# Stores of attended rows and finished pixels moved from the scalar engine's queue to the sync engine's in the columns stage, with a third buffer for attended rows

## The chip, the cores and the metric

The kernel runs on one core of a Trainium2 chip. The metric is the device time of one execution in microseconds (us). The core has five engines that run their own instruction lists and meet at semaphores: TensorE (PE, matmuls into PSUM), VectorE (DVE), ScalarE (ACT), GpSimd (POOL) and SyncE (SP). SP computes nothing here: it only waits and issues DMAs. ACT computes and, in this kernel, issues DMAs as well. A DMA is issued by an engine's instruction, which stands in that engine's list and waits its turn like any other; the transfer then runs by itself and raises a semaphore when it has landed.

## What is computed

The input `x` has 8 images of 256 channels and 160 x 160 pixels, float32.

```
q, k, val = prelu(bn(conv1x1(feature, q_w))), the same with k_w, with v_w      # 256 -> 32 channels
qr = q.transpose(0, 3, 2, 1).reshape(B * W, H, IC)
kr = k.transpose(0, 3, 1, 2).reshape(B * W, IC, H)
att = softmax(matmul(qr, kr), axis=-1)                                         # per column of an image
for w, g, b, m, var, d in (d1, 1), (d2, 3), (d3, 5):                           # dilated 3x3 convolutions
    t = relu(bn(dconv(val, w, d)))
    branches.append(matmul(att, t.transpose(0, 3, 1, 2).reshape(B * W, H, IC)))
res = concatenate(branches, axis=0).reshape(B, W, H, 3 * IC).transpose(0, 3, 2, 1)
out = prelu(bn(conv1x1(res, o_w)) + feature)
```

The concatenation runs over the batch axis and is then read as 96 channels, so the rows attended for an image are scattered over the projections of several images. That is why attended rows go through a DRAM tensor, `attended`, and are read back in another shape.

## The kernel before

Each image b passes through two stages. The **rows stage** (`rows_to_qkvt`) reads x in 16 steps s, forms q, k and v, and convolves v. The **columns stage** (`columns`) walks over 40 units u, each of four image columns: scores, softmax, transposition of the probabilities, and the product with the convolved values ("attend"), which lands in PSUM (`pv_ps`). DVE's `normalise` divides it by the denominator into `obuf`, and three DMAs (`ATT_DMAS`, one for each branch) store `obuf` to `attended`.

There are two kinds of columns stage. In the first `LEAD` = 3 images a unit is attention alone. From the fourth image on (`k` is not None, five images) a unit also finishes four rows of an earlier image's output, called chunk v = u: load 240 KB of attended rows (`zt`) and 640 KB of x (`xbuf`), transpose (`turn_z`), copy (`keep_zc`), project (`project`), add x (`residual`, three DVE instructions into `zbuf`), take the negative part on ACT (`negative_part`, into `rbuf`), finish on DVE (`prelu_out`), and store 640 KB of `zbuf` to `out`. Below, the first kind is called a lead stage and the second a mixed stage. After the eighth image a **tail** projects the three images that are left; the change doesn't touch its loop.

The order of work on each engine is written by hand. In a unit u of a mixed stage it is:

- PE: `turn_z(u)`, `scores(u+1)`, `project(u)`, `attend(u-1)`, `turn_prob(u)`.
- DVE: `keep_last_tile(u-1)`, `row_max(u+1)`, `prelu_out(u-1)`, `residual(u)`, `turn_rest(u)`, `normalise(u-1)`.
- ACT: `keep_first_tiles(u-1)`, `keep_zc(u)`, `negative_part(u-1)`, `exponentials(u+1)`, `store_out(u-1)`, `store_attended(u-2)`.
- SP: `load_for_proj(v)`: wait for `zt_turned`, load `zt`, wait for `z_added`, load `xbuf`. In the last units it also loads the first steps of the next image's x into columns of `t_main` that are free by then (`early_rows`, two DMAs of 800 KB for each of four steps).

`zbuf`, `xbuf` and `obuf` have two buffers each. DVE's `residual(u)` waits (L751) until the store of chunk u-2 has landed, as both use `zbuf[u % 2]`; `normalise(u)` waits (L741) until the store of unit u-2 has landed, as both use `obuf[u % 2]`. `obuf` shares its memory with `v_img` of the rows stage, so the first v instruction of an image (L684) waits until all attended rows of the image before are stored. Many semaphores get a credit at the start (`CREDIT`), so that the first wait of a ring passes: `z_done` and `o_kept` have 1, `z_out` has 16. With it, `act.wait_ge(z_done, k * NCH + v + 2)` means that chunk v is finished.

Of the kernel before, what the change touches and what calls it, by code (L numbers as in the profile page):

```python
# [12 lines left out]
B, C, H, W = 8, 256, 160, 160  # L13
# [41 lines left out]
COL_D, COL_O = 3, 6  # L55
assert NCH == WG and NCH % RING == 0 and BLK == NQ == G + 1
# [35 lines left out]
def build(nc, x, wq, wk, wv, wd1, wd2, wd3, wo, bn_row, bn_col, alpha, out):  # L92
# [8 lines left out]
    with ExitStack() as ctx:  # L101
# [42 lines left out]
        with ExitStack() as columns_stage:  # L144
# [5 lines left out]
            obuf = sb("obuf", [128, 2, ND, NQ * IC], columns_stage)  # L150
# [6 lines left out]
        def carve(img, parts, at, count, n):  # L157
# [57 lines left out]
        att_out = [sem(f"att_out{m}") for m in (0, 1)]  # L215
# [31 lines left out]
                  att_out[0]: 16, att_out[1]: 16, z_out[0]: 16, z_out[1]: 16,  # L247
# [5 lines left out]
        def _(sp):  # L253
# [46 lines left out]
            def load_for_proj(k, v, m):  # L300
# [7 lines left out]

                sp.wait_ge(z_added, (k * NCH + v) * 3 + 3)
                sp.dma_start(xbuf[:, m], x_rows[target, :, :, v * (R * W):(v + 1) * (R * W)]).then_inc(xb_in[m], 16)  # L310

            def attended_stored(images):
                for m in (0, 1):
                    sp.wait_ge(att_out[m], images * (NH * ATT_DMAS * 16) + 16)
                sp.sem_inc(waited, 1)

            def columns_stage_loads(b, k, prefetch=True):
# [304 lines left out]
        def _(dve):  # L622
# [45 lines left out]
            def keep_qkv(b, s):  # L668
                for n in range(3):
# [11 lines left out]
                    else:  # L681
                        if s == 0:
                            for i in (0, 1):
                                dve.wait_ge(att_out[i], b * (NH * ATT_DMAS * 16) + 16)  # L684
# [50 lines left out]
            def normalise(b, U, i, m):  # L735
# [5 lines left out]
                dve.wait_ge(att_out[m], (b * NH + i) * (ATT_DMAS * 16) + 16)  # L741
                dve.tensor_tensor(obuf[:, m].rearrange("p r (q c) -> p q r c", q=NQ),  # L742
# [20 lines left out]
            def columns(b, k=None):  # L763
                row_max(b * NCH, 0)
                for u in range(WG):
# [11 lines left out]
                    if u > 0:  # L777
                        normalise(b, U - 1, (u - 1) // 2, 1 - m)
# [3 lines left out]
                normalise(b, b * NCH + (WG - 1), NH - 1, 1)  # L782
# [39 lines left out]
        def _(act):  # L822
# [48 lines left out]
            def store_attended(b, u, m):  # L871
                act.wait_ge(o_kept, b * NCH + u + 2)
                for r in range(ND):
                    rows = bass.AP(
                        tensor=att.tensor,
                        offset=att.offset + b * (W * H * IC) + u * (H * IC) + r * (B * W * H * IC),
                        ap=[[WG * H * IC, G], [NQ * IC, IC], [1, NQ * IC]])
                    act.dma_start(rows, obuf[:, m, r]).then_inc(att_out[m], 16)  # L878

            def store_out(k, v, m):  # L880
                act.wait_ge(z_done, k * NCH + v + 2)
                act.dma_start(out_rows[(3 * k) % B, :, :, v * (R * W):(v + 1) * (R * W)], zbuf[:, m]).then_inc(z_out[m], 16)

# [20 lines left out]
            def columns(b, k=None):  # L904
                exponentials(b * NCH, 0)
                for u in range(WG):
# [16 lines left out]
                store_attended(b, WG - 2, 0)  # L923
                store_attended(b, WG - 1, 1)
                if k is not None:
                    store_out(k, NCH - 1, 1)
# [44 lines left out]
            for m in (0, 1):  # L971
                act.wait_ge(z_out[m], (B - LEAD) * NH * 16 + 16)
                act.wait_ge(att_out[m], B * NH * ATT_DMAS * 16 + 16)
# [31 lines left out]
```

## Time and profile before

| | us |
|---|---|
| median of 3 runs | 4142.52 |
| lowest and highest | 4137.09, 4157.9 |
| the profiled execution, its own time | 4131.93 |
| its span | 4129.9 |

The span is read in stages. The three lead stages follow rows stages within the first 1120 us; the five mixed stages each lie behind a rows stage between some 1300 and 3585 us; the tail takes the rest. Over the span PE is busy 90%, its weight loads 69%, DVE 55%, ACT 41%, POOL 19%. These shares are means over stages with different limits, so the rows below are taken from single stages, and where a unit repeats, from single units.

### The profile page before, as it was taken

The page shows a single profiled execution, that of the slowest core. Times are in us where ns is not written, and L with a number is a line of the kernel's source. Part 1 is how long each engine was busy: PE and PEld are TensorE (multiplying, and loading weights), DVE is VectorE, ACT ScalarE, POOL GpSimd, SP SyncE. Part 2 cuts the span into 40 slices and gives each one's busy share as a digit, 9 for nine tenths or more (in the row PEclk, how much of TensorE's full clock was granted, in tenths as well). Part 3 has the DMA queues.
Part 4 walks back from the last instruction along what each step waited for, and adds up shares of the span by engine and source line. Part 5 has one row for each costly group of instructions (what it writes and reads, how often), then busy time and mean ns, then how long its engine had stood idle before and what let it go on. Part 6 is the DMA issues. An engine that isn't in the chain of part 4 may idle for free.

```text
span 4129.9 us, 168538 instructions
## 1 busy us (share of the span) xinstructions
PE 3714.8 (90%) x70112; PEld 2835.7 (69%) x70112; DVE 2267.1 (55%) x4084; ACT 1704.7 (41%) x3365; POOL 776.1 (19%) x669
## 2 busy tenths in 40 slices
PE   7998999899899998999989998999989999878887
PEld 3686578468747885578855887568875688655555
DVE  5154335425443775347752576526764277587878
ACT  3253335325333553235532454424543255344444
POOL 0062035005301331023300233003320033100000
PEclk9999999999999999999999999999999999897878
DMA  8124323611533777447773578616785177799999
GB/s 271 39 60 153 130 59 109 209 40 51 162 130 115 255 254 236 137 144 256 261 247 101 169 255 287 236 39 222 252 275 198 52 251 255 232 374 324 375 318 357
DMA packets 571360, 814.45 MB, mean 197 GB/s; under 512 B 67872, under 2 KB 406784, under 8 KB 570624
## 3 DMA queue, kind: packets, MB, share of 16 engines
q1 hardware_dynamic: 356864, 515.44, 38.5%
q10 hardware_dynamic: 213760, 288.39, 20.1%
q8 instruction: 560, 9.18, 0.9%
q14 instruction: 176, 1.44, 0.1%
HBM read 499.65 MB, written 288.36 MB: 191 GB/s over the span
## 4 chain that ended last, share of the span: by engine, by line
PE 45%; DMA 18%; ACTq 11%; DVE 11%; ACT 7%; issue 7%; POOL 0%; SPq 0%; DVEq 0%; POOLq 0%
DMA attended<-obuf 11%; PE lo L484 10%; PE hi L484 10%; ACTq L878 9%; PE hi L451 7%; DVE zbuf L760 6%; PE hi L455 4%; PE lo L514 4%; DMA out<-t_main 4%; PE hi L618 4%; ACT rbuf L902 3%; DMA xa<-x 3%; PE hi L539 3%; ACT zc L896 2%; PE hi L543 2%
## 5 line engine op out<-in xcount | busy, mean ns | idle before, releaser
L564 PE MATMUL hi<-zc,wout 97*128 97x256 f32 (+1 forms) x2400 | 501.3, 360 | 87.5 <-ACT zc L896 85.9
L889 ACT ACTIVATE prob<-lo,nmax 128x160 f32<-128x160 f32 x1600 | 488.0, 400 | 175.1 <-DVE nmax L721 174.8
L869 ACT ACTIVATE probT<-lo 128x512 f32<-128x512 f32 x320 | 191.2, 597 | 856.1 <-PE lo L527 528.2
L564 PEld LDWEIGHTS hi<-zc,wout 97*128 97x128 f32 x2400 | 420.5, 195 | 175.3 <-ACT zc L896 130.6
L514 PE MATMUL lo<-k_img,qdiag 128*128 128x160 f32 x3200 | 508.1, 307 | 29.0 <-POOL qdiag L392 25.0
L392 POOL TENSOR_TENSOR qdiag<-q_img,signed_quarter 128x640 f32<-128x640 f32 x320 | 511.7, 1600 | 8.0 <-PE lo L514 7.9
L402 POOL TENSOR_TENSOR t_apart<-t_rest,quarter 128x388 f32<-128x388 f32 x320 | 267.5, 836 | 1198.3 <-PE hi L543 1198.3
L514 PEld LDWEIGHTS lo<-k_img,qdiag 128*128 128x128 f32 x3200 | 454.3, 194 | 37.7 <-issue 31.6
L484 PE MATMUL hi<-v_img,wconv 32*32 32x320 f32 (+7 forms) x13824 | 413.7, 503 | 27.3 <-issue 26.9
L618 PE MATMUL hi<-k_img,wout 96*128 96x320 f32 x960 | 352.7, 520 | 94.3 <-ACT k_img L938 83.3
L742 DVE TENSOR_TENSOR obuf<-hi,rden 128x480 f32<-128x480 f32 x320 | 210.5, 658 | 410.7 <-DMA attended<-obuf 398.8
L484 PE MATMUL lo<-v_img,wconv 32*32 32x480 f32 (+5 forms) x13824 | 412.2, 505 | 25.2 <-issue 24.2
L837 ACT ACTIVATE leak<-hi,leakbias,alphas 128x400 f32<-128x400 f32 (+1 forms) x384 | 272.2, 712 | 350.6 <-DVE k_img L676 130.3
L539 PE MATMUL hi<-t_apart,pcol 128*32 128x97 f32 x12800 | 342.3, 254 | 62.0 <-DVE probT L733 44.9
L721 DVE TENSOR_REDUCE nmax<-lo 128x3 f32<-128x480 f32 (+1 forms) x640 | 337.0, 567 | 85.6 <-PE lo L514 85.4
L484 PEld LDWEIGHTS hi<-v_img,wconv 32*32 32x32 f32 x13824 | 283.7, 103 | 141.7 <-issue 84.8
L484 PEld LDWEIGHTS lo<-v_img,wconv 32*32 32x32 f32 x13824 | 279.1, 103 | 147.3 <-issue 92.2
L451 PE MATMUL hi<-xa,wqkv 128*32 128x400 f32 x3072 | 307.8, 519 | 55.0 <-issue 22.2
L760 DVE SCALAR_TENSOR_TENSOR zbuf<-rbuf,unleak,zbuf 128x1280 f32<-128x1280 f32 x200 | 309.9, 1550 | 81.8 <-ACT rbuf L902 80.6
L539 PEld LDWEIGHTS hi<-t_apart,pcol 128*32 128x32 f32 x12800 | 272.6, 112 | 109.2 <-issue 83.4
L618 PEld LDWEIGHTS hi<-k_img,wout 96*128 96x128 f32 x960 | 204.0, 223 | 193.9 <-DVE t_main L799 94.0
L543 PE MATMUL hi<-t_main,probT 128*32 128x97 f32 x12800 | 334.2, 250 | 0.0
(75 smaller groups left out, 4256.0 us busy)
## 6 DMA issues: line engine op xcount, KB each, us to landing
xa<-x SPq DMA_DIRECT2D x192, 800.0 KB, 7.6
xbuf<-x SPq DMA_DIRECT2D x200, 640.0 KB, 6.4
out<-zbuf ACTq DMA_DIRECT2D x200, 640.0 KB, 4.9
attended<-obuf ACTq DMA_DIRECT2D x960, 80.0 KB
t_main<-x SPq DMA_DIRECT2D x120, 640.0 KB, 9.7
out<-t_main ACTq DMA_DIRECT2D x120, 640.0 KB, 7.7
t_main<-x SPq DMA_DIRECT2D x64, 800.0 KB, 11.3
zt<-attended SPq DMA_DIRECT2D x200, 240.0 KB, 6.1
```

The lines of the kernel that those rows point to most:

```text
L392: pool.tensor_tensor(qdiag[:, m].rearrange("c q (g p) -> c q g p", g=G), q_img[:, u, :].rearrange("c (p q) -> c q p", q=NQ).unsqueeze(2).t ...
L451: mm = pe.matmul(bank[IC * g:IC * g + IC, 0:PXQ], wqkv[:, t, n, :], rows[:, :, :, WG * g:WG * g + WG].rearrange("p n r w -> p r n w"), sta ...
L484: mm = pe.matmul(banks[IC * o:IC * o + IC, g, 0:rows * cols].rearrange("p (r w) -> p r w", r=rows)[:, r0:r1, c0:c1], wconv[IC * g:IC * g + ...
L514: mm = pe.matmul(s_ps[n][:, H * a:H * a + H], qdiag[:, m, q, :], k_img[:, u, :], start=True, stop=True)
L539: pe.matmul(pv_ps[IC * g:IC * g + IC, NV * q:NV * q + NV], pcol[:, m, q, :], t_apart[:, m, g, :], start=(q == 0), stop=False)
L543: mm = pe.matmul(pv_ps[IC * g:IC * g + IC, NV * q:NV * q + NV], probT[:, m, q, IC * g:IC * g + IC], t_main[:, WG * g + u, :], start=False, ...
L564: mm = pe.matmul(pr_parts[n][:, f, :], wout[:, 128 * f:128 * f + 128], zc[:, m, y:z], start=True, stop=True)
L618: pe.matmul(tail_pr[2 * n + f][:, 0:2 * W], wout[0:NB, 128 * f:128 * f + 128], ring_zc[:, m % 2, 2 * W * n:2 * W * n + 2 * W], start=True, ...
L721: dve.tensor_reduce(nmax[:, m, a:z], s_ps[n][:, 0:H * (z - a)].rearrange("p (q j) -> p q j", j=H), AX_X, ALU.max, negate=True).then_inc(ma ...
L760: dve.scalar_tensor_tensor(out=z, in0=rbuf[:, :], scalar=unleak[:, 3:4], in1=z, op0=ALU.mult, op1=ALU.add).then_inc(z_done, 1)
L878: act.dma_start(rows, obuf[:, m, r]).then_inc(att_out[m], 16)
L889: act.activation(prob[:, m, q].rearrange("p (n c) -> p n c", n=NQ), s_ps[n][:, H * a:H * a + H].rearrange("p (c n) -> p n c", n=NQ), ACT.E ...
```

## The change

Three edits:

1. In the columns stages the stores are issued by SP. `store_attended` and `store_out` leave ACT's list. In a lead stage SP stores unit u and, after units 35 to 38, loads one early step of x each (before: all four early steps in one go). In a mixed stage SP's step v is now: load `zt(v)`, store attended rows of unit v-3, store chunk v-3, load `xbuf(v)`, and in steps 35 to 38 one early step of x.
2. `obuf` has three buffers (`MO` = 3), with three semaphores `att_out`; `normalise(u)` waits for the store of unit u-3.
3. The counts of the waits on `att_out` follow (`TURNS`: 14, 13 and 13 units).

```diff
+MO = 3
+TURNS = tuple(len(range(m, NCH, MO)) for m in range(MO))
...
-            obuf = sb("obuf", [128, 2, ND, NQ * IC], columns_stage)
+            obuf = sb("obuf", [128, MO, ND, NQ * IC], columns_stage)
...
+            def store_attended(b, u):
+                sp.wait_ge(o_kept, b * NCH + u + 2)
+                for r in range(ND):
+                    rows = bass.AP(
+                        tensor=att.tensor,
+                        offset=att.offset + b * (W * H * IC) + u * (H * IC) + r * (B * W * H * IC),
+                        ap=[[WG * H * IC, G], [NQ * IC, IC], [1, NQ * IC]])
+                    sp.dma_start(rows, obuf[:, u % MO, r]).then_inc(att_out[u % MO], 16)
+
+            def store_out(k, v):
+                sp.wait_ge(z_done, k * NCH + v + 2)
+                sp.dma_start(out_rows[(3 * k) % B, :, :, v * (R * W):(v + 1) * (R * W)], zbuf[:, v % 2]).then_inc(z_out[v % 2], 16)
...
                 for v in range(NCH):
-                    load_for_proj(k, v, v % 2)
+                    load_z(k, v, v % 2)
+                    if v > 2:
+                        store_attended(b, v - 3)
+                        store_out(k, v - 3)
+                    load_x(k, v, v % 2)
                     if prefetch and v >= NCH - EARLY_X - 1 and v < NCH - 1:
                         early_rows(b + 1, b, v - (NCH - EARLY_X - 1) + 1)
+                for v in range(NCH - 3, NCH):
+                    store_attended(b, v)
+                    store_out(k, v)
...
                 first_rows(b + 1, b + 1)
-                for s in range(1, EARLY_X + 1):
-                    early_rows(b + 1, b, s)
+                for u in range(WG):
+                    store_attended(b, u)
+                    if u >= WG - EARLY_X - 1 and u < WG - 1:
+                        early_rows(b + 1, b, u - (WG - EARLY_X - 1) + 1)
...
-                dve.wait_ge(att_out[m], (b * NH + i) * (ATT_DMAS * 16) + 16)
-                dve.tensor_tensor(obuf[:, m].rearrange("p r (q c) -> p q r c", q=NQ),
+                o = u % MO
+                dve.wait_ge(att_out[o], b * (TURNS[o] * ATT_DMAS * 16) + (u // MO) * (ATT_DMAS * 16) + 16)
+                dve.tensor_tensor(obuf[:, o].rearrange("p r (q c) -> p q r c", q=NQ),
...
                     if u + 1 < WG:
                         exponentials(U + 1, 1 - m)
-                    if k is not None and u > 0:
-                        store_out(k, u - 1, 1 - m)
-                    if u > 1:
-                        store_attended(b, u - 2, m)
```

SP's list in the middle of a mixed stage, one step. The kernel before (ISA and REGISTER_ALU rows only set or wait; the names in brackets are the semaphores that are waited for):

```order
L307 ISA [waits zt_turned]
L307 DMA zt<-attended 80x2x384
L309 ISA
L310 ISA [waits z_added]
L310 DMA xbuf<-x 128x2x640
```

The same step in the changed kernel:

```order
L309 DMA zt<-attended 80x2x384
L323 REGISTER_ALU
L329 ISA [waits o_kept]
L329 DMA attended<-obuf 4x32x160
L329 ISA
L329 DMA attended<-obuf 4x32x160
L329 ISA
L329 DMA attended<-obuf 4x32x160
L333 DMA out<-zbuf 128x2x640 [waits z_done]
L314 ISA
L315 ISA [waits z_added]
L315 DMA xbuf<-x 128x2x640
```

Four stores now stand between the two loads, and the store of finished pixels stands behind the wait for `o_kept`.

DVE's list in the same place of the changed kernel, from `residual` to `normalise` of one unit:

```order
L781 ISA [waits z_out1,xb_in1]
L782 TENSOR_TENSOR zbuf<-hi,xbuf 128x2x256 [waits pr_done]
L781 REGISTER_ALU
L782 TENSOR_TENSOR zbuf<-hi,xbuf 128x2x256 [waits pr_done]
L781 REGISTER_ALU
L782 TENSOR_TENSOR zbuf<-hi,xbuf 128x2x128 [waits pr_done]
L753 ISA
L756 STREAM_TRANSPOSE pcol<-prob 128x160 [waits pv_done,exp_done]
L763 REGISTER_ALU
L765 RECIPROCAL rden<-hi 128x5 [waits pv_done]
L770 TENSOR_TENSOR obuf<-hi,rden 128x5x3x32 [waits att_out0,den_done]
```

The order on DVE is that of the kernel before: `residual(u)`, with its wait for the landed store of chunk u-2 (`z_out`), stands ahead of the instruction that writes `obuf` and raises `o_kept`. Only the number of the `att_out` semaphore there is new.

## Rows read from the trace of the kernel before

**Rows 1.** Waits over the whole span: us in total, times, longest us.

```profile
DVE obuf L742 <- DMA attended<-obuf: 398.8, 212, 6.1
PEld hi L564 <- ACT zc L896: 130.6, 180, 4.8
```

**Rows 2.** Timeline, one unit of the first mixed stage: start us, duration us, engine.

```profile
1442.26 1.61 DVE L754 TENSOR_TENSOR zbuf<-hi,xbuf 128x512 f32<-128x512 f32 x3
1442.50 0.39 ACTq L882 DMA_DIRECT2D out<-zbuf  x1
...
1443.06 2.42 ACTq L878 DMA_DIRECT2D attended<-obuf  x3
...
1444.03 0.39 SPq L310 DMA_DIRECT2D xbuf<-x  x1
1444.04 0.15 DVE L738 RECIPROCAL rden<-hi 128x5 f32<-128x5 f32 x1
...
1445.52 0.66 DVE L742 TENSOR_TENSOR obuf<-hi,rden 128x480 f32<-128x480 f32 x1 [1.33 <-DMA attended<-obuf]
1445.53 0.60 ACT L869 ACTIVATE probT<-lo 128x512 f32<-128x512 f32 x1 [3.37 <-PE lo L527]
...
1446.82 2.25 PEld L564 LDWEIGHTS hi<-zc,wout 97*128 97x128 f32 x12 [0.52 <-ACT zc L896]
...
1449.43 1.61 DVE L754 TENSOR_TENSOR zbuf<-hi,xbuf 128x512 f32<-128x512 f32 x3
```

**Rows 3.** Busy time of PE, PEld, DVE, ACT, POOL by stretch; granted clock, DMA share, GB/s.

```profile
1440.00:1500.00 60.00, 57.59 (x952) 51.59 (x954) 43.48 (x83) 32.69 (x78) 19.15 (x16) 1.00 0.76 252
3580.00:4130.00 550.00, 432.79 (x1995) 297.47 (x1984) 418.68 (x603) 236.20 (x361) 0.00 (x0) 0.83 0.97 342
```

**Rows 4.** Stores of `out`, issue to landing, in 1340 to 1540 us and, second, 1540 to 1620.

```profile
DMA to landing us min/median/max: 4.2/4.8/5.6
...
DMA to landing us min/median/max: 3.4/5.0/10.1
```

**Rows 5.** Timeline, one unit in the middle of the first lead stage.

```profile
302.07 1.04 PE L539 MATMUL hi<-t_apart,pcol 128*32 128x97 f32 x40
...
302.86 0.57 ACTq L878 DMA_DIRECT2D attended<-obuf  x1
...
303.59 1.26 ACTq L878 DMA_DIRECT2D attended<-obuf  x2
...
304.01 0.19 DVE L738 RECIPROCAL rden<-hi 128x5 f32<-128x5 f32 x1 [1.07 <-PE hi L543]
...
304.32 0.66 DVE L742 TENSOR_TENSOR obuf<-hi,rden 128x480 f32<-128x480 f32 x1
...
305.93 1.04 PE L539 MATMUL hi<-t_apart,pcol 128*32 128x97 f32 x40
```

**Rows 6.** Timeline, the end of the first lead stage, then the next image's first matmul.

```profile
338.96 16.73 SPq L265 DMA_DIRECT2D t_main<-x  x8
...
340.75 1.04 PE L539 MATMUL hi<-t_apart,pcol 128*32 128x97 f32 x40
...
383.33 1.04 PE L539 MATMUL hi<-t_apart,pcol 128*32 128x97 f32 x40 [0.82 <-DVE probT L733]
...
388.67 3.73 PE L451 MATMUL hi<-xa,wqkv 128*32 128x400 f32 x24 [3.46 <-issue]
```

**Rows 7.** PE's first scores and last attend, first and last mixed stage: duration ns, first and last start.

```profile
L514 PE MATMUL lo<-k_img,qdiag x400: 298/299/635, 1308.8 to 1594.4; 128*128 128x160 f32 x134
L543 PE MATMUL hi<-t_main,probT x1600: 243/247/249, 1322.0 to 1614.7; 128*32 128x97 f32 x178
...
L514 PE MATMUL lo<-k_img,qdiag x400: 298/299/631, 3290.2 to 3565.5; 128*128 128x160 f32 x134
L543 PE MATMUL hi<-t_main,probT x1600: 243/247/249, 3303.5 to 3581.3; 128*32 128x97 f32 x178
```

**Rows 8.** Timeline, the projection of the last chunk in the first mixed stage.

```profile
1604.46 4.34 PEld L564 LDWEIGHTS hi<-zc,wout 97*128 97x128 f32 x12 [2.19 <-ACT zc L896]
```

More of the change, by code:

```diff
@@ L214, in build @@
         o_kept = sem("o_kept")
-        att_out = [sem(f"att_out{m}") for m in (0, 1)]
+        att_out = [sem(f"att_out{m}") for m in range(MO)]
         xb_in = [sem(f"xb_in{m}") for m in (0, 1)]
@@ L246, in build @@
                   z_added: 6, z_done: 1, pr_done: 1, zt_turned: 2, zc_kept: 2,
-                  att_out[0]: 16, att_out[1]: 16, z_out[0]: 16, z_out[1]: 16,
+                  **{a: 16 for a in att_out}, z_out[0]: 16, z_out[1]: 16,
                   last_turned: 2 * RING, last_added: 4 * RING, last_z_done: 2, **{z: 16 for z in last_z_out}}
@@ L312, in attended_stored @@
             def attended_stored(images):
-                for m in (0, 1):
-                    sp.wait_ge(att_out[m], images * (NH * ATT_DMAS * 16) + 16)
+                for m in range(MO):
+                    sp.wait_ge(att_out[m], images * (TURNS[m] * ATT_DMAS * 16) + 16)
                 sp.sem_inc(waited, 1)
+            def store_attended(b, u):
[9 more added lines that the diff above has]
+                sp.dma_start(out_rows[(3 * k) % B, :, :, v * (R * W):(v + 1) * (R * W)], zbuf[:, v % 2]).then_inc(z_out[v % 2], 16)
             def columns_stage_loads(b, k, prefetch=True):
@@ L682, in keep_qkv @@
                         if s == 0:
-                            for i in (0, 1):
-                                dve.wait_ge(att_out[i], b * (NH * ATT_DMAS * 16) + 16)
+                            for i in range(MO):
+                                dve.wait_ge(att_out[i], b * (TURNS[i] * ATT_DMAS * 16) + 16)
                         dve.scalar_tensor_tensor(
@@ L733, in keep_last_tile, with normalise @@
                 dve.tensor_copy(probT[:, m, FIRST], pt_ps[1][:, 0:128]).then_inc(pt_kept, 1)
-            def normalise(b, U, i, m):
+            def normalise(b, U, u, m):
                 dve.wait_ge(pv_done, U + 3)
@@ L777, in columns @@
                     if u > 0:
-                        normalise(b, U - 1, (u - 1) // 2, 1 - m)
+                        normalise(b, U - 1, u - 1, 1 - m)
                 keep_last_tile(b * NCH + (WG - 1), 1)
@@ L781, in columns @@
                     prelu_out(k * NCH + (WG - 1), 1)
-                normalise(b, b * NCH + (WG - 1), NH - 1, 1)
+                normalise(b, b * NCH + (WG - 1), WG - 1, 1)
             with dve.Fori(0, LEAD) as b:
@@ L869, in keep_first_tiles @@
                 act.activation(probT[:, m, 0:FIRST].rearrange("p a i -> p (a i)"), pt_ps[0][:, :], ACT.Copy).then_inc(pa_kept, 1)
[L871 to L882, printed above, removed]
             def exponentials(U, m):
@@ L922, in columns @@
                     negative_part(k * NCH + (WG - 1), 1)
[L923 to L926, printed above, removed]
             with act.Fori(0, LEAD) as b:
@@ L972, in _ @@
                 act.wait_ge(z_out[m], (B - LEAD) * NH * 16 + 16)
-                act.wait_ge(att_out[m], B * NH * ATT_DMAS * 16 + 16)
+            for m in range(MO):
+                act.wait_ge(att_out[m], B * TURNS[m] * ATT_DMAS * 16 + 16)
 _BN = ("gamma", "beta", "mean", "var")
```

4 lines of the change are left out of this document (3 added, 1 removed).

## The prediction

> **What bounds the kernel now.** I read the waits of the whole span first. DVE stands 398.8 us in front of `obuf`, waiting for stores of attended rows, and PE's weight loads stand 130.6 us in front of the projection, waiting for ACT's copy `zc` [rows 1]. A wait costs only where its engine is late for somebody, so I went on to single units.
>
> In a mixed stage the same DVE row comes back after 1449.43 - 1442.26 = 7.17 us [rows 2]. In that unit DVE waits 1.33 us for the store, but PE waits only 0.52 us, for `zc`; PE is busy 57.59 of 60 us [rows 3]. The 0.52 us belong to ACT: its three stores take from 1443.06 to 1445.48, its next activation starts at 1445.53, and the `zc` copies come behind that [rows 2]. So ACT, blocked by issuing stores, holds PE back a little. Without it PE would need 7.17 - 0.52 = 6.65 us for a unit. That is all there is to gain in the quiet part of a mixed stage.
>
> In the middle of a lead stage a unit takes 305.93 - 302.07 = 3.86 us and PE's rows follow each other without a wait [rows 5]. At the end it is different: SP issues eight loads of x from 338.96 on, and the last six attends then take 383.33 - 340.75 = 42.6 us, where 6 x 3.86 = 23.2 would do [rows 6]. Stores and loads compete there. A mixed stage lasts from its first scores to its last attend 1614.7 - 1308.8 = 305.9 us with such loads, and 3581.3 - 3290.2 = 291.1 us in the last image, which has none to prefetch [rows 7]: the loads cost 14.8 us.
>
> **Part 1, lead stages.** SP stores unit u right after `normalise(u)` and three buffers give the store three units of time. DVE's waits at the end go. Bound of the gain: 42.6 - 23.2 = 19.4 us in each of three images. Something comes back. SP's list now alternates one step of x with a store. Eight loads took 16.73 us to issue [rows 6], so a pair takes 4.2, and three stores take 1.99 (302.86 to 304.85, [rows 5]). Four steps then need 4 x (4.2 + 2.0) = 25 us from `normalise(35)` on, and the last store stands behind all of them, landing some 30 us after it (an estimate: 25 + 2 of its issue + 3 to land). The next image's first v instruction on DVE waits for that store. PE would be there after 4 x 3.86 + 5.3 (from 383.33 to 388.67, [rows 6]) + some 4 = 25 us. So 5 to 6 us come back and 13 us are left. Both ends: 19.4 if the last store is in time, 0 if the queue stays blocked. Sum: 3 x 13 = 39 us gained, between 0 and 58.
>
> **Part 2, ACT in mixed stages.** ACT loses one issue of `out` and three of attended rows, 3.0 us from 1442.50 to 1445.48 [rows 2]. `zc` then comes in time and PE's 0.52 us could go. Whether they do depends on part 3.
>
> **Part 3, the store of finished pixels moves behind `o_kept`.** This is the term that decides. Before, ACT issues the store of chunk u-1 at 1442.50, a moment after `prelu_out(u-1)`, while DVE is in `residual(u)`. It lands in 4.8 us in the median [rows 4], at 1447.3, and `residual(u+1)`, which reuses its buffer, begins at 1449.43: 2.1 us to spare. In the changed list SP first waits for `o_kept` of unit v-3, issues three stores, and only then the store of chunk v-3. With v = u+2: the store of chunk u-1 waits for `normalise(u-1)`, which DVE does after `residual(u)`. And `residual(u+1)` waits until that same store has landed. So each unit now contains a closed loop, of which nothing overlaps:
>
> - from the start of `residual(u)` to the reciprocal: 1444.04 - 1442.26 = 1.78 us [rows 2], and from there to the end of the `obuf` instruction, when it doesn't wait for a store, 304.98 - 304.01 = 0.97 [rows 5]. Together 2.75.
> - from DVE's end to the issue on a queue that waits for it: `residual` ends at 1443.87 and SP issues at 1444.03, 0.16 [rows 2].
> - three issues of attended rows: 1.99 in the lead stage [rows 5], 2.42 in the mixed stage behind another store [rows 2]. I take 2.1.
> - to the next issue: 1443.06 - 1442.89 = 0.17 [rows 2].
> - the store of 640 KB, issue to landing: 4.2 at least and 4.8 in the median of the quiet stretch, 3.4 the shortest of any [rows 4]. I take 4.5, since `xbuf` is now loaded behind it instead of beside it, but attended rows are just ahead of it.
> - from the landing to DVE: 0.1, an estimate from the 0.05 between ACT's last issue and its next row [rows 2].
>
> Sum: 2.75 + 0.16 + 2.1 + 0.17 + 4.5 + 0.1 = 9.78 us, against 7.17. Other work of a unit fits inside: PE needs 6.65, ACT and DVE less. The 0.52 us of part 2 vanish in the new wait. The low end is 2.75 + 0.16 + 1.99 + 0.17 + 3.4 + 0.1 = 8.57, the high end, with 2.42 and the slowest quiet landing of 5.6, 11.2.
>
> The loop binds from chunk 2 on, 38 times in each of five stages: 190 x (9.78 - 7.17) = 496 us lost.
>
> The Trainium skill (DMA: Bandwidth & Descriptors, "Anatomy of one DMA") fits a DMA as about 2.0 us plus bytes over 436 GB/s; for 655,360 bytes that is an estimate of 3.5 us. The rows here show 4.2 to 4.8 for this store. By the fit a unit would take 8.8 us and part 3 would cost 305 us instead of 496.
>
> **Part 4, the prefetch in mixed stages.** It cost 14.8 us a stage. With units of 9.8 us, 1.6 MB more in each of four units have more room: per unit some 3.4 MB, against 252 GB/s x 7.17 us = 1.8 MB in the quiet part [rows 3]. At the 342 GB/s that the tail reaches [rows 3], 3.4 MB take 10 us, just over a unit. I keep 5 us of the 14.8, between 0 and 15: 4 x 10 = 40 gained, between 0 and 59.
>
> **The third buffer** costs nothing in mixed stages: a store of attended rows has over two units to land. The tail's loop is as it was.
>
> **Sum.** 496 - 39 - 40 = 417 us. On the profiled execution, 4131.93 us, that gives 4549. The median of the runs shown is 10.6 us higher, so for the median 4142.5 + 417 = 4559.5, rounded 4560.
>
> **Rivals.**
>
> *The queue change pays (faster).* If the store of finished pixels landed before DVE wants its buffer in spite of its later issue, PE would be the bound at 6.65 us: 200 x 0.52 = 104, and 58 and 59 at the ends of lead and mixed stages, 221 us in all: 3921. For it speaks that ACT is on the path in rows 2 and that PE is nearly saturated. Against it: the loop without landing is already 5.28 us, so the landing would have to take less than 7.17 - 5.28 = 1.9 us even to break even, and the shortest in [rows 4] is 3.4. The Trainium skill (same page, "Issuing engines are not separate DMA queues") says that issuing from several engines only saves the sequencer's time. By that rule moving stores between queues has only this good side, since the transfers themselves don't change. I give it 6%, mostly for a dependence that I misread.
>
> *A short loop.* Landings near 3.4 us and units of 8.6: 190 x 1.4 = 266, less 98 for the ends: 4310. 9%.
>
> *TensorE's clock falls too.* PE would then idle about 3 us in each unit of 9.8. Where it idled 2.19 us, the projection's weight loads took 4.34 us [rows 8] instead of 2.25 [rows 2], and in the tail, where PE is busy 79%, the granted clock is 0.83 [rows 3]: about a third of the time at the lower of its two levels, 1.2 GHz. A whole unit at that level is 2 x 6.65 = 13.3 us, longer than the loop. A third of the units: 0.66 x 9.8 + 0.34 x 13.3 = 11.0, so 190 x 3.8 = 722 less 79: 4785. Against it: at 9.8 us a slow unit has 3 us of slack to hide part of it. 14%.
>
> *Near no change*: needs a landing of about 2.3 us. 2%.
>
> **How the numbers follow.** My forecast has 69%. With a unit between 9.0 and 10.6 it spans 190 x 1.8 - 79 = +263 to 190 x 3.4 - 79 = +567, so 4405 to 4710. The range for 8 in 10 takes in a part of the short loop and of the slow clock: 4340 to 4800. This kernel can be told from no change at about 0.5%: faster by more 0.06, within 0.02, slower by more 0.92.
>
> **What would show it.** In a mixed stage, DVE's first `residual` row should wait for a landing of `out`, 2 to 3 us a unit, some 500 us in all, and recur every 9 to 10.6 us; DVE's wait for attended rows should all but vanish; SP should wait for `obuf` on DVE ahead of its stores; PE should wait for `residual` ahead of `turn_z`. ACT should show no wait that ends with an issue. In lead stages the last six attends should take some 23 us, and v's first DVE instruction wait 5 us. The prediction is wrong if mixed units take about 7 us: then DVE's wait for `zbuf` isn't closed in a loop. If they take over 11 and the granted clock is near 0.8, the third rival holds.

## The result, and the profile after

| | before | after |
|---|---|---|
| median, us | 4146.4 | 4606.2 |
| lowest and highest | 4137.1, 4157.9 | 4596.5, 4618.0 |
| the profiled execution (its span) | 4131.9 (4129.9) | 4618.0 (4615.9) |

The changed kernel takes 1.112 times as long (95% interval 1.110 to 1.115), 460 us more by the medians and 486 by the two profiled executions: the one before is faster than the lowest in the table, the one after is the slowest of its four. The forecast was 4560, with a range of 4340 to 4800.

Where DVE waited 398.8 us for stores of attended rows [rows 1], the waits of the changed kernel (us in total, times, longest) show none of that in the columns stages, and something larger in its place:

```profile
DVE zbuf L782 <- DMA out<-zbuf: 666.4, 190, 8.2
...
PE hi L582 <- DVE zbuf L782: 402.3, 171, 7.3
...
DVE v_img L712 <- DMA attended<-obuf: 38.8, 3, 15.5
```

190 times is 5 stages x 38 chunks: from chunk 2 on, `residual` waits for the store of the chunk two before it, every time. The same for SP's queue:

```profile
SPq L329 <- DVE obuf L770: 1281.2, 308, 55.2
```

These totals are of the whole span, lead stages included. SP stands in front of the stores of attended rows, with the store of `out` behind that wait. One unit of the first mixed stage, to set beside [rows 2] (start us, duration us, engine, idle time before and what ended it):

```profile
1448.85 1.62 DVE L782 TENSOR_TENSOR zbuf<-hi,xbuf 128x512 f32<-128x512 f32 x3 [3.50 <-DMA out<-zbuf]
...
1450.52 0.76 PE L582 MATMUL hi<-ident,zt 80*96 80x80 f32 x8 [2.51 <-DVE zbuf L782]
...
1450.92 0.66 DVE L770 TENSOR_TENSOR obuf<-hi,rden 128x480 f32<-128x480 f32 x1
...
1451.74 2.10 SPq L329 DMA_DIRECT2D attended<-obuf  x3
...
1452.93 3.61 PE L591 MATMUL hi<-zc,wout 97*128 97x256 f32 x12
...
1453.58 1.54 DVE L788 SCALAR_TENSOR_TENSOR zbuf<-rbuf,unleak,zbuf 128x1280 f32<-128x1280 f32 x1
1453.94 0.45 SPq L333 DMA_DIRECT2D out<-zbuf  x1
1454.69 1.78 SPq L315 DMA_DIRECT2D xbuf<-x  x1
...
1458.55 1.62 DVE L782 TENSOR_TENSOR zbuf<-hi,xbuf 128x512 f32<-128x512 f32 x3 [3.43 <-DMA out<-zbuf]
```

Read it as the closed loop of the prediction: `residual` starts at 1448.85, `obuf` is written by 1451.58, SP issues from 1451.74 to 1453.84, `out` goes at 1453.94, and DVE starts again at 1458.55, when it has landed. 9.70 us. PE waits 2.5 us for `residual` in front of `turn_z`. The store of `out` itself is no slower than before, 4.9 us in the median of 1340 to 1540 us against 4.8 [rows 4]:

```profile
DMA to landing us min/median/max: 3.9/4.9/5.8
```

Busy time by engine, granted clock, DMA share and GB/s of the same stretch, which is 1.00, 0.77 and 254 in the kernel before:

```profile
1340.00:1540.00 200.00, 158.00 (x2305) 141.46 (x2303) 107.31 (x200) 81.67 (x181) 49.35 (x42) 0.88 0.59 182
```

Nothing is busier: every engine and the DMA have more idle time. The first and the last mixed stage, as in [rows 7]:

```profile
L541 PE MATMUL lo<-k_img,qdiag x400: 299/342/631, 1285.5 to 1672.9; 128*128 128x160 f32 x134
L570 PE MATMUL hi<-t_main,probT x1600: 244/247/249, 1300.0 to 1694.4; 128*32 128x97 f32 x178
...
L541 PE MATMUL lo<-k_img,qdiag x400: 299/299/555, 3673.4 to 4044.0; 128*128 128x160 f32 x134
L570 PE MATMUL hi<-t_main,probT x1600: 244/247/368, 3686.6 to 4064.9; 128*32 128x97 f32 x178
```

408.9 us instead of 305.9, and 391.5 instead of 291.1. Read this way for every stage (first scores to last attend, and from there to the next image's first scores), the 486 us of the two profiled executions divide as follows:

| part | before | after | difference |
|---|---|---|---|
| up to the first mixed stage: three lead images | 1308.8 | 1285.5 | -23.3 |
| five mixed stages | 1513.2 | 2014.0 | +500.8 |
| rows stages between them | 759.3 | 765.4 | +6.1 |
| from the last attend to the end | 548.6 | 551.0 | +2.4 |

### The profile page after: what moved, and what is told of

Its sections match the earlier page's. It is cut to its first block, busy times and chain, and to the rows that moved or that the text cites. A ratio compares the mean times of both kernels' runs of the same rounds, so it can differ in the third digit from the quotient of the medians.

```text
span 4615.9 us, 168336 instructions
## 1 busy us (share of the span) xinstructions
PE 3896.4 (84%) x70112; PEld 2994.9 (65%) x70112; DVE 2295.9 (50%) x4084; ACT 1750.3 (38%) x3365; POOL 775.9 (17%) x669
## 4 chain that ended last, share of the span: by engine, by line
PE 43%; DMA 27%; DVE 11%; SPq 9%; issue 7%; DVEq 1%; ACT 1%; POOL 0%; ACTq 0%; POOLq 0%
DMA out<-zbuf 20%; PE lo L511 9%; PE hi L511 9%; SPq L329 8%; PE hi L478 6%; PE lo L541 5%; DVE zbuf L782 4%; PE hi L482 4%; PE hi L645 3%; DMA out<-t_main 3%; PE hi L566 3%; DVE obuf L770 3%; DMA xa<-x 3%; PE hi L570 2%; DVE t_main L833 2%
## 5 line engine op out<-in xcount | busy, mean ns | idle before, releaser
L782 DVE TENSOR_TENSOR zbuf<-hi,xbuf 128x512 f32<-128x512 f32 (+1 forms) x600 | 324.2, 595 | 669.1 <-DMA out<-zbuf 666.4
L541 PE MATMUL lo<-k_img,qdiag 128*128 128x160 f32 x3200 | 619.7, 352 | 29.3 <-POOL qdiag L419 24.9
L541 PEld LDWEIGHTS lo<-k_img,qdiag 128*128 128x128 f32 x3200 | 558.2, 230 | 37.5 <-issue 31.6
L591 PE MATMUL hi<-zc,wout 97*128 97x256 f32 (+1 forms) x2400 | 542.4, 381 | 2.7 <-ACT zc L911 2.7
L582 PE MATMUL hi<-ident,zt 80*96 80x80 f32 x1600 | 189.1, 275 | 403.2 <-DVE zbuf L782 402.3
L591 PEld LDWEIGHTS hi<-zc,wout 97*128 97x128 f32 x2400 | 478.0, 218 | 66.5 <-ACT zc L911 3.9
L748 DVE TENSOR_REDUCE nmax<-lo 128x3 f32<-128x480 f32 (+1 forms) x640 | 347.4, 571 | 304.3 <-PE lo L541 303.3
L582 PEld LDWEIGHTS hi<-ident,zt 80*96 80x96 f32 x1600 | 149.9, 150 | 446.4 <-DVE zbuf L782 445.8
L511 PE MATMUL lo<-v_img,wconv 32*32 32x320 f32 (+6 forms) x13824 | 409.9, 505 | 26.8 <-issue 26.0
L566 PE MATMUL hi<-t_apart,pcol 128*32 128x97 f32 x12800 | 334.7, 250 | 19.4 <-DVE probT L760 14.7
```

The costliest lines, as they stand in the source:

```text
L511: mm = pe.matmul(banks[IC * o:IC * o + IC, g, 0:rows * cols].rearrange("p (r w) -> p r w", r=rows)[:, r0:r1, c0:c1], wconv[IC * g:IC * g + ...
L541: mm = pe.matmul(s_ps[n][:, H * a:H * a + H], qdiag[:, m, q, :], k_img[:, u, :], start=True, stop=True)
L566: pe.matmul(pv_ps[IC * g:IC * g + IC, NV * q:NV * q + NV], pcol[:, m, q, :], t_apart[:, m, g, :], start=(q == 0), stop=False)
L591: mm = pe.matmul(pr_parts[n][:, f, :], wout[:, 128 * f:128 * f + 128], zc[:, m, y:z], start=True, stop=True)
L748: dve.tensor_reduce(nmax[:, m, a:z], s_ps[n][:, 0:H * (z - a)].rearrange("p (q j) -> p q j", j=H), AX_X, ALU.max, negate=True).then_inc(ma ...
L782: dve.tensor_tensor(zbuf[:, m, :, part], pr_parts[n], xbuf[:, m, :, part], ALU.add).then_inc(z_added, 1)
```

## The experiments

One table first. "With" is the mean length of the four mixed stages with a prefetch of x, "without" the length of the last one. A unit is worked out from "without" as 7.17 + (length - 291.1) / 38, against the kernel before, and so holds for the last mixed stage alone. The ratios are to the kernel before, with 95% intervals.

| kernel | median us | ratio | with | without | unit |
|---|---|---|---|---|---|
| before | 4142 to 4146 | 1 | 305.5 | 291.1 | 7.17 |
| changed | 4606.2 | 1.112 (1.110 to 1.115) | 405.6 | 391.5 | 9.81 |
| pixels after one of three attended stores | 4345.1 | 1.046 (1.042 to 1.050) | 348.6 | 340.0 | 8.46 |
| half of the pixels stored | 4476.1 | 1.078 (1.074 to 1.083) | 381.6 | 353.5 | 8.81 |
| pixels first | 4157.6 | 1.003 (1.000 to 1.005) | 318.8 | 286.0 | 7.04 |
| pixels one chunk earlier, ahead of x | 4127.0 | 0.997 (0.995 to 0.999) | 307.8 | 288.9 | 7.11 |
| the same, lead loads one unit later | 4110.7 | 0.993 (0.990 to 0.995) | 308.7 | 291.4 | 7.18 |
| third buffer only | 4131.7 | 0.998 (0.996 to 1.001) | 305.4 | 290.0 | 7.14 |
| SP in the lead stages only | 4112.3 | 0.993 (0.991 to 0.996) | 305.6 | 290.5 | 7.15 |
| attended rows on SP, pixels on ACT | 4089.0 | 0.986 (0.983 to 0.989) | 304.9 | 277.1 | 6.80 |
| the same, lead loads one unit later | 4074.2 | 0.981 (0.978 to 0.985) | 303.2 | 279.7 | 6.87 |
| attended rows on SP, pixels on ACT, two steps of x after the stage | 4015.4 | 0.969 (0.967 to 0.971) | 292.3 | 281.8 | 6.93 |
| changed, with two buffers | 4592.9 | 1.107 (1.104 to 1.110) | 403.8 | 388.0 | 9.72 |

The last mixed stage is not like the other four in one more way: in SP's program it stands outside the loop over images, and there the stores of attended rows are issued faster. One unit of it in the changed kernel:

```profile
3803.91 1.62 DVE L782 TENSOR_TENSOR zbuf<-hi,xbuf 128x512 f32<-128x512 f32 x3 [3.94 <-DMA out<-zbuf]
...
3806.67 1.71 SPq L329 DMA_DIRECT2D attended<-obuf  x3
...
3807.58 2.34 PE L591 MATMUL hi<-zc,wout 97*128 97x256 f32 x12
...
3808.42 0.49 SPq L333 DMA_DIRECT2D out<-zbuf  x1
```

Three issues take 1.71 us instead of the 2.10 above. So the difference of "with" and "without" is not the prefetch alone where SP stores. Over the 28 units from `residual` of chunk 4 to that of chunk 32, ahead of all early steps, a unit takes on average, in the four stages and in the last: before 7.21 and 7.22, changed 9.95 and 9.81, half of the pixels 9.33 and 8.79, pixels first 7.35 and 7.06, pixels on ACT 6.95 and 6.86.

**Is it the loop, and is the place of one store in SP's list what closes it?** My theory was the loop of the prediction. The rivals were that one queue carries too much, and that TensorE's lower clock makes the unit. The sharpest test moves one store by two places and keeps every byte:

```diff
                     sp.dma_start(rows, obuf[:, u % MO, r]).then_inc(att_out[u % MO], 16)
+                    if r == 0 and k is not None:
+                        store_out(k, u)
```

> The changed kernel, but the store of finished pixels is issued after the first of the three stores of attended rows, still behind the wait for o_kept. Theory: the loop stays closed but is shorter by two of the three issues, 2/3 of 2.10 us = 1.4 us a unit. 190 units x 1.4 = 266 us less than the changed kernel: about 4340. Rival (the unit is set by the queue's bandwidth or by PE's clock): within 50 us of 4606, as the same bytes and the same instructions are there.

4345.1 us measured. The store of `out` now goes after one issue, not three, and 261 us go with it, where 266 were worked out. The unit is 8.46 us. The bytes, the queue and the instructions are the same, so a rival that sets the unit by them alone foretells no such gain. The landing also shortened, from 4.9 to 4.4 us in the median of 1340 to 1540 us, so a smaller part of the gain is not issue time. The granted clock rose too, from 0.88 to 0.96 in that stretch, with PE busy for a larger share of it.

**What does the transfer weigh in the loop?** This kernel stores one half of each chunk and leaves the other out:

```diff
-                sp.dma_start(out_rows[(3 * k) % B, :, :, v * (R * W):(v + 1) * (R * W)], zbuf[:, v % 2]).then_inc(z_out[v % 2], 16)
+                sp.dma_start(out_rows[(3 * k) % B, :, 0:1, v * (R * W):(v + 1) * (R * W)], zbuf[:, v % 2, 0:1]).then_inc(z_out[v % 2], 16)
```

> The changed kernel, but only one of the two halves of each chunk of finished pixels is stored in the mixed stages (320 of 640 KB; the other half of those outputs is left out). Theory: only the transfer's part of the landing shrinks, 0.33 MB at 340 to 370 GB/s or 0.9 us of 4.9; a unit takes 8.8 us instead of 9.7 and the kernel about 4606 - 190 x 0.9 = 4435. If the landing were mostly bytes (rival: a loaded queue), it would halve: 2.4 us a unit less, about 4150. If it were all fixed latency: 4606.

4476.1 us, 41 above the expectation. The landing in the quiet stretch fell by 0.8 us in the median:

```profile
DMA to landing us min/median/max: 3.3/4.1/5.6
```

The unit of the last stage is 8.81, what was expected. What is missing lies in the four other stages, which take 28 us more than the last; in the changed kernel that is 14. More than half of this is not prefetch: ahead of all early steps their units already take 9.33 us, against 8.79 in the last stage, and are only 0.6 us shorter than those of the changed kernel. So halving the bytes takes a sixth off the landing: most of it isn't the transfer of these bytes.

**Opening the loop.** In the next kernel SP issues the pixels ahead of the wait for `o_kept`:

```diff
                     if v > 2:
-                        store_attended(b, v - 3)
                         store_out(k, v - 3)
+                        store_attended(b, v - 3)
```

> The changed kernel, but in each step of a mixed stage SP issues the store of finished pixels ahead of the wait for o_kept and the three stores of attended rows. Theory (a loop from residual over normalise, three issues and the landing of out back to residual): the loop opens, DVE's wait for zbuf <- out (666 us in the changed kernel) goes below 50 us, a mixed unit falls from 9.7 to 6.7 us, where PE is the bound, a stage without prefetch from 391 to about 272 us, and the whole kernel comes to 4000 to 4060 us. Rival 1 (one queue carries too much, its transfers land late whatever their order): a unit stays above 8.5 us and the time above 4400. Rival 2 (TensorE's lower clock makes the unit): the granted clock stays near 0.87 in the mixed stages and the time above 4300.

4157.6 us: 449 us of the loss are gone, so the order in SP's list was the cause. But the expectation of 4000 to 4060 was missed by 100: DVE still waits 320 us for `out` in 180 waits, where less than 50 was expected. The trace has `out` landing late, in 7.8 us in the median, and the unit still ends in a wait for it:

```profile
1442.04 2.11 SPq L329 DMA_DIRECT2D attended<-obuf  x3
...
1444.44 0.40 SPq L315 DMA_DIRECT2D xbuf<-x  x1
...
1445.11 0.34 SPq L309 DMA_DIRECT2D zt<-attended  x1
1445.54 0.80 SPq L333 DMA_DIRECT2D out<-zbuf  x1
...
1446.53 1.62 DVE L782 TENSOR_TENSOR zbuf<-hi,xbuf 128x512 f32<-128x512 f32 x3 [1.54 <-DMA out<-zbuf]
```

The store is first in its step, but the step before ended with the loads of `xbuf` and `zt`. They go out 1.1 and 0.4 us ahead of it: 880 KB in front of its 640 KB. In the changed kernel `out` is issued first and `xbuf` and `zt` behind it, and it lands in 4.9.

**Is that SP's queue, or the loads in flight, on whatever queue?** Here pixels are issued by ACT again, first piece, and attended rows stay on SP, second piece:

```diff
                     if u + 1 < WG:
                         exponentials(U + 1, 1 - m)
+                    if k is not None and u > 0:
+                        store_out(k, u - 1, 1 - m)
...
                     if v > 2:
                         store_attended(b, v - 3)
-                        store_out(k, v - 3)
```

> The changed kernel, but the stores of finished pixels are issued by ACT again, at their old place after the exponentials; attended rows are stored by SP. Theory: no loop, ACT is blocked by one issue of 0.39 us instead of 3.0, PE's wait for zc (0.52 us a unit) goes: a mixed unit of 6.7 us, the kernel at 4000 to 4060 us, within 20 us of the kernel with the store of out issued first on SP. Rival (ACT's issues were not what held PE in the kernel before): a unit stays at 7.2 us and the time is about 4120, the 23 us of the lead stages below the kernel before.

4089.0 us, faster than the kernel before, but 30 to 90 us above the expectation. The unit of 6.80 us is right: with ACT freed of three issues PE's wait for `zc` is gone. Stores of `out` are on another queue than the loads, and still land in 7.4 us; they too are issued just after the loads:

```profile
1443.78 0.40 SPq L315 DMA_DIRECT2D xbuf<-x  x1
...
1444.43 0.90 SPq L309 DMA_DIRECT2D zt<-attended  x1
1444.49 0.41 ACTq L899 DMA_DIRECT2D out<-zbuf  x1
...
1445.88 1.62 DVE L780 TENSOR_TENSOR zbuf<-hi,xbuf 128x512 f32<-128x512 f32 x3 [1.55 <-DMA out<-zbuf]
```

So it is not the queue; what both kernels have in common is the loads issued just ahead. No run varied their bytes alone. The missing part of the expectation is, for the most part, the prefetch: 304.9 us with it, 277.1 without, 28 us a stage instead of 14.4.

The opposite order, all on SP, with the pixels ahead of `xbuf`:

```diff
                     if v > 2:
                         store_attended(b, v - 3)
-                        store_out(k, v - 3)
+                    if v > 1:
+                        store_out(k, v - 2)
                     load_x(k, v, v % 2)
```

> The changed kernel, but SP's step v of a mixed stage is: load zt(v), attended rows of unit v-3, finished pixels of chunk v-2 (one chunk earlier), then xbuf(v). So the store of out neither waits for the o_kept of its own iteration nor has the loads of xbuf and zt of that step ahead of it. Theory A (with out issued first on SP, and with out on ACT, the landing was 7.4 to 7.8 us instead of 4.9, because 0.9 MB of xbuf and zt had been issued within the 1.1 us before it; bytes in flight ahead of the store set its landing): the landing returns to about 5 us, DVE's wait for zbuf goes below 30 us in all, a unit takes 6.7 to 6.9 us, the kernel 4010 to 4050 us. Theory B (a store on SP's queue lands late as such, because the queue also carries the loads): landing 7 us or more, a unit of 7.2 us or more, the kernel at 4130 or above.

4127.0 us and a unit of 7.11: neither theory as written. `out` lands in 6.3 us, earlier than the 7.8 but not in 5, and now it is `xbuf`, issued 0.4 us behind it, that lands late and that DVE waits for (226.3 us in 181 waits). First `out`, then `xbuf`, issue to landing, 3320 to 3520 us:

```profile
DMA to landing us min/median/max: 5.9/6.3/7.2
...
DMA to landing us min/median/max: 7.4/7.7/8.4
```

The three large DMAs of a unit go out within 1.7 us of each other in all three of these kernels, and one of them is always late. In the kernel before, `out` and `xbuf` go out at 1442.50 and 1444.03 [rows 2] and `zt` behind them, spread by waits, and they land in 4.8, 6.4 and 6.1 us in the median:

```profile
1445.31 0.32 SPq L307 DMA_DIRECT2D zt<-attended  x1
```

**The parts of the change by themselves.** The third buffer alone, all stores on ACT as before (the `MO` and `TURNS` edits only):

> The kernel before with three buffers for attended rows and nothing else: all stores stay on ACT. Theory: the quiet units don't change (7.17 us mixed, 3.86 lead: there the chain runs through ACT's issues, not through the wait for obuf). At the ends of the lead stages, where six units took 42.6 us, a store gets 3.9 us more to land: most of the 19.4 us an image come back, 50 us in all, with no give-back; at the ends of the mixed stages some 10 us of 14.8 in each of four. About 4060 us. Rival (stores and loads at those ends are limited by bandwidth, not by when the buffer comes free): 4130 to 4150.

4131.7 us; the interval of the ratio reaches 1. My expectation of 4060 fails, and the time lies in the rival's 4130 to 4150. A lead stage takes 178 us instead of 180. The rows at the end of the first one show what I had not seen. SP issues eight early loads of x and then four more there, from 340 to 370 us:

```profile
346.63 0.55 ACTq L898 DMA_DIRECT2D attended<-obuf  x1
...
362.58 4.90 ACTq L898 DMA_DIRECT2D attended<-obuf  x2
...
375.40 6.20 ACTq L898 DMA_DIRECT2D attended<-obuf  x3
376.05 1.85 PE L558 MATMUL hi<-t_apart,pcol 128*32 128x97 f32 x40 [4.12 <-ACT probT L889]
```

The issue itself is slow now. Count and duration in ns (min/median/max) of ACT's issues of attended rows from 340 to 390 us:

```profile
L898 ACTq DMA_DIRECT2D attended<-obuf x26: 554/1316/3859, 339.6 to 387.8; - x26
```

In the kernel before the same stretch has 554/555/1170. There DVE waited for the landing, as the second buffer wasn't free; with a third one DVE doesn't wait, more stores are in flight beside the loads, and the wait comes back as ACT's issue. While ACT issues it can't copy `probT`, for which PE waits. The buffer only moved the wait. The rival's bandwidth stands beside this account: from 340 to 360 us the DMA share is 0.97, at 324 GB/s, and in the kernel before 1.03, at 341. With SP as the issuer the slow issue holds nobody who computes. That may be why the lead stages of the changed kernel gain. It may as well be that the early steps start later: behind the store of unit 35, at 354.89 us instead of 338.96 [rows 6], so that for 16 us more of the stage's end no load of x is under way. No run here parts the two, as every kernel with SP as the issuer also has the later loads. And two buffers in the changed kernel (`MO = 2`):

> The changed kernel with two buffers for attended rows instead of three (the third edit undone). Theory: in the mixed stages a store of attended rows lands long before its buffer is wanted (units of 9.7 us), so nothing changes there; at the ends of the lead stages, where the stores stand behind steps of x on SP's queue, DVE waits for obuf again and part of the 20 us a stage that the changed kernel gains there is lost: 4606 + 10 to 45 us. If the third buffer did nothing anywhere: 4606. If it carried part of the mixed stages: over 4660.

4592.9 us, 13 below the changed kernel, not above. DVE does wait for `obuf` again, as expected, but hardly at all:

```profile
DVE v_img L712 <- DMA attended<-obuf: 22.8, 3, 7.9
DVE obuf L770 <- DMA attended<-obuf: 15.8, 6, 4.9
```

These 15.8 us in the stages are about made up by the wait of the next image's first v instruction, 22.8 us instead of 38.8: the last store was late anyway. The third buffer is worth nothing measurable in either kernel: with two buffers and with three the changed kernel has intervals that touch, 1.104 to 1.110 and 1.110 to 1.115.

SP as the issuer in the lead stages only; in the mixed stages SP's list has only loads and ACT's list again has:

```diff
                         exponentials(U + 1, 1 - m)
+                    if k is not None and u > 0:
+                        store_out(k, u - 1, 1 - m)
+                    if k is not None and u > 1:
+                        store_attended(b, u - 2, (u - 2) % MO)
```

> Stores issued by SP in the lead stages only, as in the changed kernel; in the mixed stages all stores are issued by ACT as in the kernel before, with three buffers. Theory: the loss of the changed kernel is all in the mixed stages and is gone; the lead stages keep what the changed kernel's trace shows, 23 us less than before (20 a stage less, 12 given back in the rows stage behind); the mixed ends gain with the third buffer as in the kernel with the third buffer alone. About 4080 us, 4123 if the third buffer brings nothing in the mixed stages.

4112.3 us. The whole loss is gone with the mixed stages' stores back on ACT; the lead stages gain what they gain in the changed kernel, and the third buffer adds nothing in the mixed ones (305.6 and 290.5 us). It lies 11 us below my second number and 32 above the first.

**The give-back behind the lead stages.** The early steps of x one unit later, once with all stores on SP, once with pixels on ACT:

```diff
-                    if u >= WG - EARLY_X - 1 and u < WG - 1:
-                        early_rows(b + 1, b, u - (WG - EARLY_X - 1) + 1)
+                    if u >= WG - EARLY_X:
+                        early_rows(b + 1, b, u - (WG - EARLY_X) + 1)
```

> The kernel with out issued one chunk earlier, and in the lead stages each early step of x is loaded one unit later, so that the last store of attended rows has three steps of loads ahead of it instead of four. Theory (in the changed kernel DVE's first v instruction of the next image waits for that last store, 36 us in three images, with 14, 10 us more in the rows stages behind): that wait falls below 10 us in all and the kernel is 20 to 36 us faster than the one with out issued one chunk earlier alone. Rival: the fourth step of x now comes too late for PE, and nothing is gained.

4110.7 us, 16 faster than without the shift, a little under the 20 to 36 expected. DVE's wait for the last store shrinks only from 37.7 us in all to 28.8, where less than 10 was expected.

> The kernel with attended rows stored by SP and finished pixels by ACT (4089), with the early steps of x in the lead stages one unit later, so that the last store of attended rows has one step less ahead of it. The same shift gave 16 us beside the other order on SP; the wait of DVE's first v instruction (38 us in that trace) should fall to about a third. Expected 4070 to 4078; 4089 if the shift only mattered there.

4074.2 us, as expected, 15 faster by the medians, though the wait fell to 29.2 us and not to a third of 38. It accounts for about 9 us of the 15, and the intervals of the two ratios, 0.983 to 0.989 and 0.978 to 0.985, overlap, so the gain here is not clear of noise.

**A version that beats both.** Pixels on ACT, attended rows on SP, and two of the four early steps of x only after the stage's last store:

```diff
-                    if prefetch and v >= NCH - EARLY_X - 1 and v < NCH - 1:
-                        early_rows(b + 1, b, v - (NCH - EARLY_X - 1) + 1)
+                    if prefetch and v in (36, 37):
+                        early_rows(b + 1, b, v - 35)
                 for v in range(NCH - 3, NCH):
                     store_attended(b, v)
+                if prefetch:
+                    for s in (3, 4):
+                        early_rows(b + 1, b, s)
```

(and the same in the lead stages)

> The same kernel (attended rows on SP, finished pixels on ACT) with only two early steps of x loaded inside a columns stage (units 36 and 37) and the other two after its last store, in lead and mixed stages. Theory: with pixels on ACT the mixed stages take 305 us with prefetch and 277 without, so the loads cost 28 us a stage, by filling the queues in front of stores and of xbuf; half of them moved out of the stage gives back about half, 4 x 14 = 56 us, and the last store in the lead stages has two steps ahead of it instead of four, 20 to 36 us in all. Together 4000 to 4025. Rival: steps 3 and 4 now come too late for PE's q, k and v, and the rows stages grow by what the columns stages lose: about 4070 to 4090.

4015.4 us, within the 4000 to 4025 expected, 0.969 of the kernel before (0.967 to 0.971). The mixed stages with prefetch take 292.3 us instead of 304.9 and the rows stages behind them 189.9 us on average instead of 189.4: the late steps still come in time. Behind the lead stages the rows stages take 192.1 us instead of 200.9. DVE's wait for the last store in the lead stages is down to a third:

```profile
DVE v_img L715 <- DMA attended<-obuf: 12.7, 2, 8.7
```

## Why the prediction was right, and where it missed

*Part 3, the loop.* Right, by mechanism and nearly by size. Its terms were 2.75 + 0.16 + 2.1 + 0.17 + 4.5 + 0.1 = 9.78 us; the unit shown above has 2.73, 0.16, 2.10, 0.10 and 4.61 from issue to DVE, 9.70. The last stage gives 9.81, the four others 9.95 ahead of their early steps. The 38 waits a stage are there as counted, but each is longer than named: 666.4 / 190 = 3.5 us, not 2 to 3, and 666 in all, not 500. That the place of the store in the list is the cause is shown by the kernel that moves it by two issues (-261 us) and by those that issue it ahead of that wait, first on SP (-449 us) or on ACT (-517 with the attended rows on SP, -494 with all of the mixed stages' stores on ACT).

*Part 4, the prefetch in mixed stages.* Missed. I took 10 of 14.8 us a stage as gained, since a longer unit has more room. The difference with and without is 405.6 - 391.5 = 14.1 us, so by whole stages 37 of the 40 us did not come. Some 5 us of the 14.1 are no prefetch, but the longer unit inside SP's loop, 9.95 against 9.81. Where the early steps stand, from `residual` of chunk 32 to the last attend, a stage takes 83.7 us with them and 74.6 without, 9.1 us more, against 14.8 in the kernel before (70.4 and 55.6). So the longer unit gave room for some 6 us, not 10. The rest stretches the loop itself, as a store of `out` goes out behind 1.6 MB of x, and DVE starts only 8.4 us after its issue:

```profile
1629.27 1.44 SPq L267 DMA_DIRECT2D t_main<-x  x2
...
1630.71 1.62 DVE L782 TENSOR_TENSOR zbuf<-hi,xbuf 128x512 f32<-128x512 f32 x3 [2.13 <-DMA out<-zbuf]
...
1635.93 1.86 SPq L333 DMA_DIRECT2D out<-zbuf  x1
...
1639.54 1.45 SPq L267 DMA_DIRECT2D t_main<-x  x2
...
1644.34 1.62 DVE L782 TENSOR_TENSOR zbuf<-hi,xbuf 128x512 f32<-128x512 f32 x3 [7.78 <-DMA out<-zbuf]
```

That unit takes 13.6 us. Counting bytes against a mean rate said that they fit; the loop asks when one store lands.

*Part 1, the lead stages.* The size of the gain is right: a stage gives 19.9 us, against the bound of 19.4, and the last six attends take about 23 us. The reason given for it, three buffers, is not: the kernel with the third buffer alone gains 2.4 us a stage, and the changed kernel with two buffers keeps 17.6 of the 19.9. The loads that start 16 us later and the issuer are what is left. The give-back is there and was too small: 5 to 6 us forecast for each image, 12 measured in the rows stages behind (202.0, 198.3 and 198.4 us instead of 187.8, 188.1 and 186.8). Net 23 us, not 39. The end of the first one, beside [rows 6]:

```profile
354.89 1.42 SPq L267 DMA_DIRECT2D t_main<-x  x2
...
362.92 3.43 SPq L329 DMA_DIRECT2D attended<-obuf  x3
...
372.51 4.24 SPq L329 DMA_DIRECT2D attended<-obuf  x3
...
381.31 3.78 SPq L329 DMA_DIRECT2D attended<-obuf  x3
...
391.18 0.74 DVE L712 SCALAR_TENSOR_TENSOR v_img<-hi,colbias,leak 128x500 f32<-128x500 f32 x1 [11.83 <-DMA attended<-obuf]
```

The mis-sized terms are the issue of three stores, taken as 2.0 us from the quiet part, which is 3.4 to 4.2 us behind loads, and the landing, taken as 3 us, which is 6 (385.1 to 391.1).

*Part 2.* ACT's issues did hold PE back by about what was said: freed of three of them, and with the loop open, a unit is 6.80 us in the last stage and 6.95 in the four others, where 6.65 was worked out as PE's own.

*The third buffer.* "Costs nothing in mixed stages" holds, and it gains nothing in the lead stages.

*The sum.* 417 us against 486 in the profiled executions: 37 of the difference come from part 4 as counted by whole stages, 16 from part 1, 8.5 from the rows stages and the tail, for which I had put nothing, and most of the rest from the unit, 9.81 instead of 9.78. By the medians the difference is 43 us.

*The rivals.* The queue change that pays is real, but not in this order: it needed the store of `out` out from behind `o_kept`, and gave 0.986 with it. TensorE's clock did fall, to 0.88 in 1340 to 1540 us, and cost little there: in the unit shown the projection takes 3.61 us, against 2.34 in the unit of the last stage shown above, and still ends at 1456.54, 2 us before `residual` starts, and PE waited 402 us in all in front of `turn_z`. The loop of 9.8 us has room for it.

The store of `out` takes 3.9 to 5.8 us from issue to landing in the changed kernel, so the measured rows were the better price. The Trainium skill's fit (DMA: Bandwidth & Descriptors, "Anatomy of one DMA") gives an estimate of 3.5 us for 640 KB, below all of these; it is a fit for DMAs issued by GpSimd, and this store is issued by SP. `out` lands in 7.4 us on ACT's queue and 7.8 on SP's with the same loads ahead of it. That agrees with the Trainium skill (the same page, "Issuing engines are not separate DMA queues"), by which issuing from several engines only saves the sequencer's time.

What the 460 us come from is a closed loop of that wait in SP's list, the issues and the landing, and the part that the change added to it stands before the store is issued.

## What to carry to other kernels

When a store moves to another engine's list, look for the wait that now stands ahead of it, and then for who waits for that store's landing: if the two are in one iteration, the sum of wait, issues and landing is a new floor for the iteration, and a further buffer in another ring didn't help here. (No run tried a third buffer for `zbuf`, the ring in the loop.) Put the store whose buffer is wanted first ahead of every wait that belongs to other data, and keep large loads out of the microsecond before it. In this kernel it cost to let an engine that computes issue stores while large loads were in flight, and a prefetch at the end of a stage was cheaper with half of it behind the stage's last store.

## What I had not expected of the hardware

- The instruction that issues a DMA took longer under load: a store of attended rows of 80 KB takes 0.55 us to issue on ACT, and with three buffers, beside SP's twelve loads of 800 KB, 1.3 us in the median of 340 to 390 us and 3.9 at most. With two buffers, where DVE waits and so fewer stores are in flight, it stayed at 0.56 in the median and 1.2 at most. The engine that issues is held for that time.
- 640 KB land in 4.8 to 4.9 us when issued 0.7 to 1.5 us ahead of the next large load, in 6.3 us when issued 0.4 us ahead of it, and in 7.4 to 7.8 us when issued 0.1 to 1.1 us behind 880 KB of loads, on the same queue or on another.
- Half of the bytes took 0.8 us off a landing of 4.9.
- The same three issues on SP took 2.1 us in the stages inside its loop and 1.7 us in the last one, outside it.
